# Smaller first gathers, turned as each lands, in an eight-core feature-interaction kernel

**Profile.** One profiled execution on the slowest core, in us unless ns is written; L12 is line 12 of the kernel. 1 busy time (PEld: TensorE's weight loads), 2 busy tenths in 40 slices (PEclk: granted clock), 3 DMA queues, 4 the chain that ended last, 5 costly groups with the idle time before them and its releaser, 6 DMA issues.

```text
span 85.9 us, 3194 instructions; the slowest of 8 cores (81.6 to 85.9 us)
## 1 busy us (share of the span) xinstructions
PE 77.1 (90%) x1243; PEld 63.6 (74%) x1243; DVE 57.0 (66%) x91; ACT 37.6 (44%) x107; POOL 26.8 (31%) x30
## 2 busy tenths in 40 slices
PE   1995966996998999999999799999999999999961
PEld 1441546772897686889998599889999999989950
DVE  3735858936999969499977877898988606200030
ACT  4200802402787733566642488258465338030140
POOL 3187750674580383700746301820000000000000
PEclk9999999999999999999999999999999999999999
DMA  0960110011000000069620175116545000000000
GB/s 3 271 172 22 26 28 0 8 28 28 4 22 14 4 21 15 14 164 265 217 51 1 28 210 154 44 20 210 183 128 149 0 0 0 4 8 0 8 0 4
DMA packets 3042, 5.42 MB, mean 63 GB/s; under 512 B 934, under 2 KB 1472, under 8 KB 3028
## 3 DMA queue, kind: packets, MB, share of 16 engines
q1 hardware_dynamic: 2180, 4.13, 16.5%
q0 software_dynamic: 704, 0.64, 3.7%
q10 hardware_dynamic: 144, 0.46, 1.8%
HBM read 5.22 MB, written 0.00 MB: 61 GB/s over the span
## 4 chain that ended last, share of the span: by engine, by line
PE 68%; DVE 10%; issue 8%; DMA 5%; another core or an unknown queue 3%; POOL 2%; ACT 1%; DVEq 0%; ACTq 0%; POOLq 0%
PE banks L366 31%; PE banks L389 22%; DVE products L654 7%; PE banks L472 6%; PE banks L414 5%; DMA rows<-table,row_sb 3%; DMA ids_sb<-ids 2%; PE banks L334 2%; PE banks L456 2%; POOL rows L305 1%; PE banks L486 1%; DVE products L702 1%; DVE cyclic L697 1%; DVE products L704 1%
## 5 line engine op out<-in xcount | busy, mean ns | idle before, releaser
L366 PE MATMUL banks<-diagonal,products 128*64 128x80 f32 (+1 forms) x832 | 33.7, 236 | 2.6 <-issue 1.3
L366 PEld LDWEIGHTS banks<-diagonal,products 128*64 128x64 f32 (+1 forms) x832 | 29.6, 134 | 7.7 <-issue 6.8
L305 POOL DMA_INDIRECT rows<-table,row_sb x22 | 25.8, 1173 | 27.2 <-PE banks L366 16.8
L670 DVE TENSOR_TENSOR t_low<-banks,t_high 128x320 fp32r<-128x320 f32 x36 | 16.6, 487 | 9.2 <-ACT t_high L537 7.2
L537 ACT ACTIVATE t_high<-banks 128x320 fp32r<-128x320 f32 x36 | 15.3, 437 | 14.0 <-PE banks L366 12.4
L664 DVE TENSOR_TENSOR products<-cyclic 128x1638 f32<-128x1638 f32 x10 | 18.6, 1856 | 0.0
L389 PE MATMUL banks<-t_high,w_high 128*128 128x320 f32 (+1 forms) x42 | 13.8, 329 | 0.1
L389 PE MATMUL banks<-t_high,w_low 128*128 128x320 f32 (+1 forms) x42 | 12.9, 307 | 0.0
L389 PE MATMUL banks<-t_low,w_high 128*128 128x320 f32 x36 | 11.1, 307 | 0.0
L654 DVE TENSOR_TENSOR products<-cyclic 128x819 f32<-128x819 f32 x11 | 10.4, 1011 | 0.2
L414 PE MATMUL banks<-t_first,w_sum 128*128 128x320 f32 (+1 forms) x28 | 8.5, 442 | 0.7 <-issue 0.7
(11 more groups left out here) (55 smaller groups left out, 44.7 us busy)
## 6 DMA issues: line engine op xcount, KB each, us to landing
w_sb<-w SPq DMA_DIRECT2D x4, 448.0 KB
top_sb<-top SPq DMA_DIRECT2D x4, 256.0 KB, 2.8
w_part<-pairs_b ACTq DMA_DIRECT2D x1, 448.0 KB
w_part<-pairs_a SPq DMA_DIRECT2D x1, 448.0 KB
w_sb<-w SPq DMA_DIRECT2D x1, 384.0 KB
rows<-table,row_sb POOLq DMA_INDIRECT x22
w_sb<-w SPq DMA_DIRECT2D x1, 320.0 KB
top_dense<-top SPq DMA_DIRECT2D x1, 32.0 KB, 2.7
```

What stands on the lines that cost most here:

```text
L305: pool.indirect_dma_start(rows[0:n, m, DIM * q:DIM * (q + 1)], None, table, bass.IndirectOffsetOnAxis(ap=row_sb[0:n, 2 * m + q:2 * m + q + ...
L366: last = nc.tensor.matmul(t_bank[row:row + count, col:col + STEP_COLS], products[:, step % RING, pair:pair + count], diagonal[:, step, :], ...
L670: nc.vector.tensor_tensor(t_low[u % 2][:, c, :], t_bank_of(u, c)[:, 0:COLS], t_high[u % 2][:, c, :], ALU.subtract).then_inc(low_kept, 1)
```

**Starting point.**

| what | us |
|---|---|
| median of the timed runs | 87.42 |
| the profiled execution's own time | 87.49 |
| its span on the slowest core (core 5) | 85.9 |
| spans of cores 0 to 3 | 81.6, 82.3, 82.2, 82.0 |
| spans of cores 4 to 7 | 83.5, 85.9, 83.8, 85.5 |
| TensorE matmuls busy on core 5 | 77.1 (90%) |
| VectorE busy | 57.0 (66%) |
| ScalarE busy | 37.6 (44%) |
| GpSimd busy | 26.8 (31%) |

**Task.**

```python
e = jnp.stack([tbl_f[ids[:, f]] for f in range(39)], axis=1)   # (512, 39, 64)
x0 = h = e
outs = []
for W in (W0, W1):                                             # (39,39,128), (39,128,128)
    h = jnp.einsum('bid,bjd,ijh->bhd', x0, h, W)
    outs.append(h)
z = jnp.concatenate(outs, axis=1).sum(axis=-1)                 # (512, 256)
h = jnp.concatenate([z, dense_ctx], axis=1)
h = jnp.maximum(h @ W_top1 + b_top1, 0.0)
h = jnp.maximum(h @ W_top2 + b_top2, 0.0)
y = h @ W_top3
```

**Modification.** The first two trios become four sets of one and two steps, each brought by one gather of 117 rows: set 0 is step 0, set 1 steps 1 and 2, set 2 step 3, set 3 steps 4 and 5. A set is turned by two matmuls against columns of the identity as soon as its one gather is there and the cyclic form of the set before has been written; ScalarE spreads all four, and VectorE only set 4 (steps 6 to 8). The gathers of that third trio wait until two product sets are done. The two weight parts are loaded and summed in two pieces, three chunks ahead of the products and four behind step 3. One of the three bank copies of VectorE goes to ScalarE, and its other two stand ahead of step 5.

```diff
-TURNS = {(1, 0): 3, (1, 3): 4, (2, 0): 5, (3, 0): 6, (3, 3): 7, (4, 3): 8, (5, 0): 9, (6, 0): 10}
+TURNS = {(1, 3): 6, (2, 0): 7, (3, 0): 8, (3, 3): 9, (4, 3): 10, (5, 0): 11, (6, 0): 12}
-GATHER_AFTER_PRODUCTS = {3: 4, 4: 6}
+GATHER_AFTER_PRODUCTS = {2: 2, 3: 5, 4: 6}
-FIRST_COPIES = ((5,), (0, 1))
-DVE_COPIES = (2, 3, 4)
-DVE_SPREADS = (1, 2)
+FIRST_COPIES = ((5,), (0, 1), (4,))
+DVE_COPIES = (2, 3)
+DVE_SPREADS = (4,)
+PACKED = 4
+W0_SPLIT = 3
+def first_of(m):
+    return (0, 1, 3, 4)[m] if m < PACKED else TRIO * (m - 2)
 def steps_of(m):
-    return min(TRIO, STEPS - TRIO * m)
+    return (1, 2, 1, 2)[m] if m < PACKED else min(TRIO, STEPS - first_of(m))
+def packed(q, m):
+    count = (2, 1)[q] if m % 2 == 0 else (1, 2)[q]
+    return slice(0, FEATURES * count) if q == 0 else slice(FEATURES * (TRIO - count), FEATURES * TRIO)
...
-            sp.dma_start(w0_parts[0][:, :, :], pairs_a).then_inc(w0_loaded, 16)
+            sp.dma_start(w0_parts[0][:, 0:W0_SPLIT, :], pairs_a[:, 0:W0_SPLIT, :]).then_inc(w0_loaded[0], 16)
+            sp.dma_start(w0_parts[0][:, W0_SPLIT:, :], pairs_a[:, W0_SPLIT:, :]).then_inc(w0_loaded[1], 16)
...
-            for m in range(TRIOS):
+            for m in range(PACKED):
+                pool.indirect_dma_start(
+                    rows[:, m // 2, DIM * (m % 2):DIM * (m % 2 + 1)], None, table,
+                    bass.IndirectOffsetOnAxis(ap=row_sb[:, m:m + 1], axis=0),
+                ).then_inc(gathered[m], 16)
+            for m in range(2, TRIOS):
...
-                pe.wait_ge(gathered[m], 32)
-                if m >= 1 and m - 1 not in DVE_SPREADS:
-                    pe.wait_ge(diagonal_ready, m)
+                pe.wait_ge(gathered[m], 16 if m < PACKED else 32)
                 if m - 1 in DVE_SPREADS:
                     pe.wait_ge(early_cyclic, DVE_SPREADS.index(m - 1) + 1)
-                n = steps_of(m) * FEATURES
-                nc.tensor.transpose(turn_bank[:, 0:n], rows[0:n, m, :], ident[0:n, 0:n]).then_inc(turned, 1)
+                elif m >= 1:
+                    pe.wait_ge(cyclic_ready, cyclic_count(m - 1))
...
+                for q in range(2):
+                    cols = packed(q, m)
+                    count = cols.stop - cols.start
+                    to = 0 if m % 2 == 0 else FEATURES * (TRIO - count // FEATURES)
+                    last = nc.tensor.matmul(turn_bank[DIM * q:DIM * (q + 1), to:to + count],
+                                            rows[:, m // 2, DIM * (m % 2):DIM * (m % 2 + 1)],
+                                            ident[0:TRIO * FEATURES, cols], start=True, stop=True)
+                last.then_inc(turned, 1)
...
             turn(0)
-            warm_up(1)
             warm_up(1, 2)
+            turn(1)
+            warm_up(1, 2)
+            turn(2)
             take_t(0, range(WHOLE), (0,))
-            turn(1)
+            turn(3)
             take_t(0, range(WHOLE), (1, 2))
             take_t(0, FIRST_ORDER, (3,))
             take_t(0, (WHOLE,), range(QUAD))
-            turn(2)
             for c in range(CHUNKS):
                 take_first_g(0, c)
-            turn(TURNS[1, 0])
+                if c == 2:
+                    turn(4)
+            turn(5)
...
             spread(0)
-            act.wait_ge(w0_summed, 1)
-            act.activation(w0_high[:, :, :], w0_sum[:, :, :], ACT.Copy).then_inc(w0_high_ready, 1)
-            spread_diagonal(1)
+            spread(1)
+            spread(2)
+            spread(3)
             for chunks in FIRST_COPIES:
...
-            for step in range(1, TRIO):
+            for step in range(1, QUAD):
                 multiply(step)
-            early_spread(1)
-            for step in range(TRIO, 2 * TRIO):
-                multiply(step)
+            sum_weights(W0_SPLIT, CHUNKS, 1)
+            dve.wait_ge(w0_added, 2)
+            dve.wait_ge(signs_set, 2 + QUAD)
+            nc.vector.tensor_scalar(w0_sum[:, WHOLE, :], w0_sum[:, WHOLE, :], tail_sign[:, :], 0.0,
+                                    ALU.mult, ALU.add).then_inc(w0_summed, 1)
+            multiply(QUAD)
             for c in DVE_COPIES:
                 dve.wait_ge(t_done, FIRST_ORDER.index(c) + 1)
                 nc.vector.tensor_copy(t_first[0][:, c, :], t_bank_of(0, c)[:, 0:COLS]).then_inc(plain_kept, 1)
+            multiply(QUAD + 1)
             keep_plain_tail(0)
-            early_spread(2)
+            early_spread(4)
```

More of the change, by code:

```diff
@@ L45 @@
 TRIOS = -(-STEPS // TRIO)
+SETS = TRIOS + 2
 SHIFTS = FEATURES // 2 + 1
@@ L75, with set_of @@
 LOAD_AFTER = (22, 24, 25, 34, 36, 41, 43, 44, 46, 48)
-FIRST_COPIES = ((5,), (0, 1))
-DVE_COPIES = (2, 3, 4)
-DVE_SPREADS = (1, 2)
+FIRST_COPIES = ((5,), (0, 1), (4,))
+DVE_COPIES = (2, 3)
+DVE_SPREADS = (4,)
+PACKED = 4
 W1_PARTS = ((0, 7), (7, 14), (14, 21), (21, 28), (28, 34), (34, FEATURES))
 WARM_UPS = 4
+W0_SPLIT = 3
+def first_of(m):
+    return (0, 1, 3, 4)[m] if m < PACKED else TRIO * (m - 2)
 def steps_of(m):
-    return min(TRIO, STEPS - TRIO * m)
+    return (1, 2, 1, 2)[m] if m < PACKED else min(TRIO, STEPS - first_of(m))
+def set_of(step):
+    return max(m for m in range(SETS) if first_of(m) <= step)
+def packed(q, m):
+    count = (2, 1)[q] if m % 2 == 0 else (1, 2)[q]
+    return slice(0, FEATURES * count) if q == 0 else slice(FEATURES * (TRIO - count), FEATURES * TRIO)
 def ap_of(base, offset, axes):
@@ L158, in build @@
         ids_loaded = sem("ids_loaded")
-        w0_loaded = sem("w0_loaded")
+        w0_loaded = [sem(f"w0_loaded{part}") for part in range(2)]
         w1_loaded = sem("w1_loaded")
@@ L164, in build @@
         rows_known = sem("rows_known")
-        gathered = [sem(f"gathered{m}") for m in range(TRIOS)]
+        gathered = [sem(f"gathered{m}") for m in range(SETS)]
         tail_cleared = sem("tail_cleared")
@@ L231, in turned_rows, with cyclic_count @@
         def turned_rows(m):
-            return turn_bank[:, 0:steps_of(m) * FEATURES].rearrange("p (t f) -> p t f", f=FEATURES)
+            skipped = first_of(m) % TRIO if m < PACKED else 0
+            columns_of = slice(skipped * FEATURES, (skipped + steps_of(m)) * FEATURES)
+            return turn_bank[:, columns_of].rearrange("p (t f) -> p t f", f=FEATURES)
+        def cyclic_count(m):
+            return m + 1 - sum(d < m for d in DVE_SPREADS)
         def cyclic_parts(m):
-            out = cyclic[:, :].rearrange("p (s f) -> p s f", f=CYCLE)[:, TRIO * m:TRIO * m + steps_of(m)]
+            out = cyclic[:, :].rearrange("p (s f) -> p s f", f=CYCLE)[:, first_of(m):first_of(m) + steps_of(m)]
             return turned_rows(m), out[:, :, 0:FEATURES], out[:, :, FEATURES:CYCLE]
@@ L302, in _ @@
                     pool.wait_ge(t_done, GATHER_AFTER_T[m])
-                n = steps_of(m) * FEATURES
+                n = steps_of(m + 2) * FEATURES
                 for q in range(2):
@@ L307, in _ @@
                         bass.IndirectOffsetOnAxis(ap=row_sb[0:n, 2 * m + q:2 * m + q + 1], axis=0),
-                    ).then_inc(gathered[m], 16)
+                    ).then_inc(gathered[m + 2], 16)
         @block.tensor
@@ L323, in turn @@
             def turn(m):
-                pe.wait_ge(gathered[m], 32)
-                if m >= 1 and m - 1 not in DVE_SPREADS:
-                    pe.wait_ge(diagonal_ready, m)
+                pe.wait_ge(gathered[m], 16 if m < PACKED else 32)
                 if m - 1 in DVE_SPREADS:
                     pe.wait_ge(early_cyclic, DVE_SPREADS.index(m - 1) + 1)
-                n = steps_of(m) * FEATURES
-                nc.tensor.transpose(turn_bank[:, 0:n], rows[0:n, m, :], ident[0:n, 0:n]).then_inc(turned, 1)
+                elif m >= 1:
+                    pe.wait_ge(cyclic_ready, cyclic_count(m - 1))
+                if m >= PACKED:
+                    n = steps_of(m) * FEATURES
+                    nc.tensor.transpose(turn_bank[:, 0:n], rows[0:n, m - 2, :], ident[0:n, 0:n]).then_inc(turned, 1)
+                    return
+                for q in range(2):
[6 more added lines that the diff above has]
+                last.then_inc(turned, 1)
             def take_t(u, chunks, steps):
@@ L358, in take_t @@
                             pe.wait_ge(products_ready, step + 1)
-                            pe.wait_ge(diagonal_ready, step // TRIO + 1)
+                            pe.wait_ge(diagonal_ready, set_of(step) + 1)
                         col = STEP_COLS * t
@@ L502, in _ @@
             act.activation(first_of_act[:, :], one[:, :], ACT.Copy)
-            act.dma_start(w0_parts[1][:, :, :], pairs_b).then_inc(w0_loaded, 16)
+            act.dma_start(w0_parts[1][:, 0:W0_SPLIT, :], pairs_b[:, 0:W0_SPLIT, :]).then_inc(w0_loaded[0], 16)
+            act.dma_start(w0_parts[1][:, W0_SPLIT:, :], pairs_b[:, W0_SPLIT:, :]).then_inc(w0_loaded[1], 16)
             def spread_cyclic(m):
@@ L513, in spread_diagonal @@
             def spread_diagonal(m):
-                x = cyclic_parts(m)[1] if m in DVE_SPREADS else turned_rows(m)
```

(40 more changed lines are left out.)

**After the run.** The kernel now needs 0.99% more time.

| | before | after |
|---|---|---|
| median of 19 runs each, us | 87.65 (87.14 to 90.16) | 88.78 (87.68 to 90.35) |
| ratio after to before, 95% interval | | 1.0099 [1.0069, 1.0129] |
| spans of cores 0 to 3, profiled execution, us | 81.6, 82.3, 82.2, 82.0 | 83.4, 86.0, 85.9, 88.5 |
| spans of cores 4 to 7, us | 83.5, 85.9, 83.8, 85.5 | 83.5, 84.2, 84.4, 85.7 |

The change makes the kernel 1.0% slower. The ratio leaves out slow executions, of which the new kernel has more (9 of its 19 took over 89 us, 2 of the old one's), and as its profiled one (90.08 us) is such, with core 3 at half clock for 3.4 us, the cores 1 and 2, which kept the clock, are read instead. The page after, core 3: busy times of the engines, and the granted clock of TensorE in 40 slices, in tenths.

A forecast was written before the change was run, and what follows sets the result against it. The prediction took VectorE to set the pace until the third quad of steps, then TensorE. From 87.4 us it took 1.0 us on the path and 1.1 us of idle stretches, giving 85.3 us, between 83.0 and 87.0.

The forecast's parts named there:

- The 1.02 us in which TensorE waits for the second gather go, since step 0 needs only the first: Before the first turn, TensorE's idle 1.02 us for the second gather would shrink by about 1.0 us.
- A spread of turned rows of 0.5 us and a bank copy of 0.49 us leave VectorE: The second trio's early spread and following copy, about 0.5 us, and one finished bank's copy, 0.49 us, go to ScalarE.
- One microsecond of weight sum and sign scaling comes in: Between VectorE's products, four sevenths of the weight sum (0.6 us) and sign scaling with waits (some 0.4 us) are added.
- net saving of 1.0 us: Ahead of the third quad, the path's savings less the added weight sum and sign scaling leave about 1.0 us.
- Of two unexplained idle stretches of VectorE, 1.12 and 1.70 us, about 1.1 us go: At VectorE's waits on TensorE's results, fewer waits would hang on TensorE, so about 1.1 of 2.8 us go.
- what VectorE saves there reaches the end: VectorE sets the pace until the third quad, then TensorE hardly idles, so earlier savings reach the end almost whole.
- The strongest way to a slower kernel: both stretches stay and the third trio's gathers come late, 88.4 us: Both idle stretches stay and held-back gathers delay the seventh step's turn by two microseconds; slower by over 2%: 0.05.

**Why the prediction was wrong.**

Forecast were 85.3 us, faster by over 2%; measured were 88.78 us against 87.65, ratio 1.0099 [1.0069, 1.0129]. The same kernel run against itself came out at 1.0057, so the loss is small, but the gain that was forecast is certainly not there.

The main cause of the measured outcome is this. On the die (four of the chip's eight cores) whose cores end last, VectorE did get 1.8 us faster into the products of steps 6 to 11 (18.93 instead of 20.71 us on a core 3 in either kernel), but on three of the four cores TensorE lost as much or more behind it: it pauses four times, 0.37 to 0.48 us each on the core read, in the 104 matmuls of the second quad (steps 4 to 7), while GpSimd issues the two gathers of the sixth trio (steps 15 to 17) directly behind four others. The quad takes 6.5 us on a core at full clock. With those two gathers taken away it took 3.82 us, the medians of three of that die's cores fell from 85.8, 85.5 and 86.8 to 84.5, 83.0 and 83.7 us, and the kernel's ratio to the one before went from 1.0099 to 0.9909 [0.9866, 0.9952]. On the other die, the good one, nothing was saved ahead of the second quad, and the turn of rows ahead of it then waits 0.91 to 2.14 us for the fourth trio's gathers, which come late.

- **"The 1.02 us in which TensorE waits for the second gather go, since step 0 needs only the first": failed.** (Step 0 is the first pair of samples, the gather brings its rows.) The first gather alone is not there earlier by that much. On core 5 it was issued at 4.58 us and landed 3.27 us later, at 7.85; in the old kernel the second gather had been issued at 5.62 and had landed 2.43 us later, at 8.05. The first products began at 8.80 us instead of 9.05 on that core, so the term of 1.0 us was worth 0.25 there, and 0.4 in the mean of the eight cores. It took the first gather to be there when TensorE fell idle; it landed almost as late as the second one had, partly because it was issued 0.41 us later in that execution than the first gather of the old kernel in its own.
- **"A spread of turned rows of 0.5 us and a bank copy of 0.49 us leave VectorE": right. "One microsecond of weight sum and sign scaling comes in": right** (0.68 + 0.29 us and a wait of 0.18). What was not in the sum are the waits that the new order brings: on six of the eight cores VectorE waits 0.27 to 0.76 us for the turn of the third trio (the matmuls that transpose its rows), which TensorE has behind three chunks of the first weights. On the good die, which has no pauses in either kernel, the six products of steps 6 to 11 began at 17.62 to 18.02 us, against 17.25 to 18.05 before. So the net saving of 1.0 us ahead of them came out as nothing, 0.15 us lost in the mean.
- **"Of two unexplained idle stretches of VectorE, 1.12 and 1.70 us, about 1.1 us go": right on VectorE, wrong on the path.** The long one went whole. The step that failed most is that what VectorE saves there reaches the end. VectorE waited there for TensorE's results, though the recorded matmuls had ended long before: in a second profile of the old kernel they end at 15.96 us, and VectorE's copy came at 19.74, while GpSimd issued four gathers in a row from 15.21 to 20.00. The old kernel's first profile had a sign of it: the chain, which the prediction had reach TensorE only at 26.90 us, runs from 14.97 on for 2.71 us through the last 32 matmuls of the first quad, and the timeline of the same core has them as 1.33 us. So the trouble on that die was most likely TensorE's in either kernel; in the new order it shows as pauses between matmuls. The Trainium skill (Perfetto Trace Analysis, Tensor Engine Instruction) says that the recorded end of a matmul is estimated from its size. The 3.8 us between end and use agree with that, and the idle stretch was to be read as TensorE being late.
- **"The strongest way to a slower kernel: both stretches stay and the third trio's gathers come late, 88.4 us": the right kind, the wrong trio.** That 88.4 lies near the measured 88.78 is luck, as the long stretch went. It is the fourth trio whose gathers, after five product sets instead of four, come late: the turn ahead of the second quad waits 0.91 us on one core of the good die and 2.14 on another, and the medians of that die's cores went up by 1.2 to 2.2 us. With the gathers' waits of before put back these cores fell to 82.35 to 82.75 us, from 84.0 to 84.4, but then the other die paused in the first quad, and the kernel took 88.71 us in the best of four runs. With three trios' gathers taken away no core paused, every core waited about 2 us for the fourth trio's rows, and the ratio was 1.0091. So either cost hides what the other would give back; a kernel at full clock without both was not measured.

That the pauses come with gathers and not with a place in TensorE's list was tested: 32 more instructions ahead left the kernel before at 1.0002 [0.9959, 1.0045], and in the new kernel the pauses stayed at the same matmuls. What stays open is why only one die of a chip pauses, and why the kernel before does not pause in its second quad: there too the sixth trio's gathers run beside it, but after GpSimd has rested for 2.1 us. That the rest makes the difference was only argued, and whether the issue or the transfer of a gather disturbs TensorE was not separated.

**What to carry to other kernels.**

Small matmuls in a row and gathers in a row should not be laid side by side without a look at every core's timeline: two gathers whose rows nobody waits for cost 1.9 points of the ratio here (1.0099 with them, 0.9909 without), because of when they ran. When an idle stretch ends on something that the chain can't name, ask which engine's *result* is late before counting it as gain; removing the wait leaves the lateness. And a wait condition counted in product sets has to be set anew when the sets ahead of it change in time: with one set more, the next quad waited up to 2 us for its rows.

**What the runs showed of the hardware that was not expected.**

- On one die of each chip (cores 0 to 3 on some, 4 to 7 on others) small matmuls of TensorE come in groups of 1 to 6 with pauses of 0.3 to 0.5 us, about 0.77 us from group to group, at the full granted clock, while gathers are issued one behind another; the other die shows none. The Trainium skill (SBUF — State Buffer, Who interferes with whom) says that TensorE never waits on another user of that memory and that DMA does not contend with compute. By that the pauses must come from somewhere else than the ports of the memory, and what that is no run here shows.
- A stretch with pauses or a long wait can be followed by the lower clock. The granted clock fell to 1.2 GHz for 3.4 us on core 3 of the new kernel, after 4.6 us in which TensorE was busy for 3.08; where the fourth trio's gathers were put back to four product sets it was 0.56 on the mean from 18 to 25 us, behind five pauses, and the kernel took 91.87 us. It does not have to follow: with three trios' gathers taken away all eight cores waited 2.01 to 2.16 us ahead of the second quad, and four ran it in 5.3 to 5.6 us, the others in 3.95 or 3.96.
- One gather's issue on core 5 of the new kernel took 1.75 us instead of 1.00. It began at 15.65 us, 0.12 us behind the start of a product of VectorE that ended at 16.53, and so on all four cores of that die; on core 2 the same gather began during a copy out of PSUM and took 1.00. The Trainium skill (SBUF — State Buffer, Who interferes with whom) says that a VectorE operation with two inputs in that memory and an operation of GpSimd that reads it exclude each other, the first one first. This gather agrees; the one at 18.94 us on core 5, beside products too, took 1.00 and does not.
